# One kernel, two changes: the delta rule's norms as row factors with its heads interleaved, and the first normalisation waiting for the input alone

### What is the reference?

```python
# first block: layer norm, then attention of 16 heads with normed, rotated q and k
x = x + _L0_attn_ref(_layernorm(x, axis=-1), ...)

# tenth block (L3_attn), 8 heads of width 128
q = l2norm(silu(h @ Wq))          # x * rsqrt(sum(x * x) + 1e-6)
k = l2norm(silu(h @ Wk))
v = silu(h @ Wv)
beta = sigmoid(h @ Wb)
alpha = exp(-exp(A_log) * softplus(h @ Wa + dt_bias))
def step(Sst, inp):               # over the tokens, for each head
    Sst = Sst * a_t[..., None, None]
    kv = jnp.einsum('bhd,bhde->bhe', k_t, Sst)
    delta = (v_t - kv) * b_t[..., None]
    Sst = Sst + jnp.einsum('bhd,bhe->bhde', k_t, delta)
    o_t = jnp.einsum('bhd,bhde->bhe', q_t, Sst) * scale
o = rms_norm(o) * o_norm_w * silu(h @ Wg)
return o.reshape(b, s, H * DV) @ Wo
```

### What was edited?

In the opening the input has a counter of its own. The first phase no longer waits for loads; the first normalisation waits for the input on VectorE, for constants and weights on TensorE and ScalarE, and ScalarE makes the bf16 copies. GpSimd's small sum moves from the first phase into the one with the first projections. In the delta rule K and Q stay unscaled: the inverse squared norm of K goes into the row weights of the Gram matrix, the inverse norm of K into a factor of V, and Q's norm into the root and factor of the output's norm. The transposes and the Gram products of the next head, its decay products and its Silu move ahead; the output transposes and the output projection of a head move into the next one. The diff, cut to its core (declarations, and lines without text, are left out):

```diff
-                sp.dma_start(X[:, :, :], d["x"]).then_inc(s["loaded"], 16)
-                sp.dma_start(CS[:, 0:EARLY_C], d["consts"][:, 0:EARLY_C]).then_inc(s["loaded"], 16)
+                sp.dma_start(X[:, :, :], d["x"]).then_inc(x_loaded, 16)
+                sp.dma_start(CS[:, 0:EARLY_C], d["consts"][:, 0:EARLY_C]).then_inc(early_loaded, 16)
...
-                act.dma_start(WT[:, 0:EARLY_W], d["weights"][:, 0:EARLY_W]).then_inc(s["loaded"], 16)
+                act.dma_start(WT[:, 0:EARLY_W], d["weights"][:, 0:EARLY_W]).then_inc(early_loaded, 16)
                 act.dma_start(RW[:, 0:EARLY_R], d["rows"][0:1, 0:EARLY_R].broadcast_to([P, EARLY_R]))\
-                   .then_inc(s["loaded"], 16)
+                   .then_inc(early_loaded, 16)
                 act.dma_start(WT[:, EARLY_W:], d["weights"][:, EARLY_W:]).then_inc(rest_loaded, 16)
...
-            @block.vector
-            def _(dve):
-                dve.wait_ge(s["loaded"], 64)
-                for dst, name in ((identb, "ident"), (causalb, "causal"), (strictb, "strict"),
-                                  (upperb, "upper"), (onesb, "ones")):
-                    dve.tensor_copy(dst[:, :], cst(name)).then_inc(s["made"], 1)
-                dve.memset(idle[:, :], 0.0).then_inc(s["made"], 1)
-                dve.wait_ge(s["made"], 6)
...
                 pool.wait_ge(s["zeroed"], 4)
-                pool.tensor_tensor(first_sum[:, :], first_sum[:, :], first_sum[:, :], ALU.mult).then_inc(s["zeroed"], 1)
+                pool.memset(idle[:, :], 0.0).then_inc(s["zeroed"], 1)
...
                 @block.vector
                 def _(dve):
+                    if opening:
+                        dve.wait_ge(x_loaded, 16)
                     norm_factors(dve, Chain(dve, s["stat"]), s["rooted"], src, eps, rms, counted)
...
                 @block.tensor
                 def _(pe):
-                    busy(pe, 7, 6)
-                    if not counted:
-                        pe.wait_ge(s["stat"], TILES)
-                        busy(pe, 7, 5)
-                    pe.wait_ge(s["stat"], (1 if counted else 2) * TILES)
-                    busy(pe, 7, 3)
+                    if opening:
+                        pe.wait_ge(early_loaded, 48)
+                    else:
+                        busy(pe, 7, 6)
+                        if not counted:
+                            pe.wait_ge(s["stat"], TILES)
+                            busy(pe, 7, 5)
+                        pe.wait_ge(s["stat"], (1 if counted else 2) * TILES)
+                        busy(pe, 7, 3)
                     for t in range(TILES):
                         pe.wait_ge(s["normed"], t + 1)
                         pe.transpose(PS[:, t // 4, (t % 4) * P:(t % 4 + 1) * P], dst[:, t, :], ident)\
                           .then_inc(s["turned"], 1)
+                    if opening:
+                        pe.wait_ge(s["cast"], 5)
                     busy(pe, 7, 4)
...
                 @block.scalar
                 def _(act):
+                    if opening:
+                        act.wait_ge(early_loaded, 48)
+                        for to, name in ((identb, "ident"), (onesb, "ones"), (causalb, "causal"), (strictb, "strict"),
+                                         (upperb, "upper")):
+                            act.activation(to[:, :], cst(name), ACT.Copy).then_inc(s["cast"], 1)
                     act.activation(idle[:, :], idle[:, :], ACT.Sqrt)
...
+        def token_qk(wq, wk, wv, rotate_norm, factor, beside=None):
...
             va = BIG[3][:, 512:512 + G]
             rs = BIG[3][:, 768:768 + G]
             wide = lambda a: a.unsqueeze(2).broadcast_to([P, G, HD])
-            with phase("made", "copied", "vec", "rooted", "ready", "turned", "evac", "twice", "vmade", "vevac") as (block, s):
...
-            FRONT, REST = 5, 20
+            gram_bank = lambda h: 4 if h == 0 else 6
...
@@ -1803,12 +1816,17 @@
                         if t >= 2:
                             waits(pe, h)("silued", t - 1)
+                        elif h > 0:
+                            waits(pe, h)("decayed", t + 1)
                         pe.matmul(PS[:, 6 + t % 2, :], HT[:, t * P:(t + 1) * P], W4[:, bass.ts(h, HALF)],
                                   start=True, stop=True).then_inc(s["projected"], 1)
...
                     def pairs(h):
-                        waits(pe, h)("silued", TILES)
+                        if h == 0:
+                            waits(pe, h)("silued", TILES)
+                        else:
+                            waits(pe, h - 1)("attn", 1)
                         for n, (left, right) in enumerate((("tri_inc", GS), ("tri_str", GU))):
...
+                    def turn(h):
+                        waits(pe, h)("silued", TILES)
+                        first = 0 if h == 0 else 6
                         for t in range(TILES):
-                            mm = pe.transpose(square(t // 4, t), SIL[:, t, 1, :], ident)
+                            mm = pe.transpose(square(first + t // 4, t), SIL[:, t, 1, :], ident)
                         mm.then_inc(s["turned"], 1)
-                        at("tcopied", 1)
-                        at("q_scaled", 1)
-                        for g in range(2):
-                            feature_products(4 + g, KH, KH, g).then_inc(s["gram"], 1)
+                        if h > 0:
+                            waits(pe, h - 1)("wcopied", 2)
                         for t in range(TILES):
                             mm = pe.transpose(square(2 + t // 4, t), SIL[:, t, 0, :], ident)
                         mm.then_inc(s["turned"], 1)
+                    def gram(h):
+                        waits(pe, h)("tcopied", 1)
+                        for g in range(2):
+                            feature_products(gram_bank(h) + g, KH, KH, g).then_inc(s["gram"], 1)
+                    def turn_out(h):
+                        if h < H - 1:
+                            waits(pe, h + 1)("tcopied", 2)
+                        for g in range(2):
+                            waits(pe, h)("onormed", g + 1)
+                            for t in range(4 * g, 4 * g + 4):
+                                mm = pe.transpose(square(2 + g, t), OO[:, t, :], ident)
...
+                    def project_out(h):
+                        for g in range(2):
+                            waits(pe, h)("ocopied", g + 1)
+                            for t in range(4 * g, 4 * g + 4):
+                                mm = pe.matmul(square(4 + g, t), tiles(OX)[:, t, :], WO[:, bass.ts(h, P)],
+                                               start=True, stop=True)
+                            mm.then_inc(s["out"], 1)
...
+                    def head(h, more):
+                        at = waits(pe, h)
+                        if h > 0:
+                            turn_out(h - 1)
+                        else:
+                            at("tcopied", 1)
...
                             mm.then_inc(s["other"], 1)
+                        if h > 0:
+                            project_out(h - 1)
                         at("decayed", 2)
                         at("tcopied", 2)
+                        at("lower", 2)
                         for g in range(2):
                             mm = feature_products(6 + g, KH, QH, g)
...
+                                elif h > 0:
+                                    waits(pe, h - 1)("added", g + 1)
                                 products(4 + g, XX, YY, g).then_inc(s["t_corrected"], 1)
                                 if l < LV - 1:
                                     products(2 + g, YY, XX, g).then_inc(s["x_corrected"], 1)
+                            if l == 2 and more:
+                                pairs(h + 1)
+                        at("scaled", 1)
...
                         if more:
-                            at("attn", 1)
-                            for t in range(3):
+                            for t in range(4):
                                 project_tile(h + 1, t)
                         for g in range(2):
                             at("zcopied", g + 1)
                             at("wcopied", g + 1)
                             wide_products(4 + g, WW, tiles(ZZ), g).then_inc(s["vmade"], 1)
                         if more:
-                            project_tile(h + 1, 3)
-                            project_tile(h + 1, 4)
+                            for t in range(4, TILES):
+                                project_tile(h + 1, t)
                         at("attn_masked", 1)
                         for g in range(2):
                             at("delta", g + 1)
                             wide_products(g, AT, tiles(ZZ), g).then_inc(s["mixed"], 1)
...
                         if more:
-                            for t in range(5, TILES):
-                                project_tile(h + 1, t)
-                            pairs(h + 1)
...
+                            turn(h + 1)
```

(179 more changed lines are left out.)

6 lines of the change are left out of this document (removed).

### What did one profiled run look like?

The page is one execution under the profiler, slowest core; times in us unless marked ns, Lnnn a source line. Parts: engine busy times, 40 slices in busy tenths (PEclk is TensorE's granted clock), DMA queues, the critical chain, the costliest instruction groups (busy, mean ns, idle before and its releaser), DMA issues. The chain is left out here.

```text
span 1501.3 us, 32559 instructions
## 1 busy us (share of the span) xinstructions
PE 1156.8 (77%) x13682; PEld 772.0 (51%) x13682; DVE 800.4 (53%) x2069; ACT 548.1 (37%) x940; POOL 280.5 (19%) x269
## 2 busy tenths in 40 slices
PE   3688899888887777782758769579888888978851
PEld 2356444465564443561635527437676666775621
DVE  4767333475575443464136674355556655563757
ACT  2345323254452223351324402144444444433540
POOL 0211000022020000023312005523333323220200
PEclk9799899999999998995789999789999999989985
DMA  5300577100000000004110214210000000000000
GB/s 200 135 2 3 132 197 195 43 2 2 2 3 1 2 2 2 0 2 146 52 42 2 84 54 128 62 63 2 2 3 2 2 2 2 2 2 0 2 1 15
DMA packets 31266, 59.80 MB, mean 40 GB/s; under 512 B 4456, under 2 KB 19432, under 8 KB 30768
## 3 DMA queue, kind: packets, MB, share of 16 engines
q1 hardware_dynamic: 25872, 46.52, 10.7%
q10 hardware_dynamic: 2688, 6.70, 1.2%
q0 software_dynamic: 2560, 4.49, 1.0%
HBM read 52.42 MB, written 9.77 MB: 41 GB/s over the span
## 5 line engine op out<-in xcount | busy, mean ns | idle before, releaser
L300 PE MATMUL PS<-identb,onesb 128*128 128x512 bf16 x481 | 138.4, 431 | 109.1 <-PEq L166 59.1
L670 POOL TENSOR_TENSOR BIG<-KT,CS 128x512 f32<-128x512 f32 x64 | 64.4, 1039 | 513.3 <-SPq L166 405.8
L300 PEld LDWEIGHTS PS<-identb,onesb 128*128 128x128 bf16 x481 | 47.8, 108 | 173.7 <-issue 108.7
L764 DVE TENSOR_REDUCE BIG<-PS 128x16 f32<-128x1024 f32 x64 | 78.3, 1224 | 67.2 <-PE PS L711 65.3
L810 ACT ACTIVATE BIG<-BIG 128x1024 f32<-128x1024 f32 x64 | 67.6, 1057 | 72.1 <-DVE BIG L765 72.1
L1521 DVE TENSOR_TENSOR BIG<-BIG 128x1024 f32<-128x1024 f32 x32 | 39.2, 1226 | 79.1 <-ACT BIG L1513 66.6
L737 PE MATMUL PS<-VD,BIG 128*64 128x18 f32 x2048 | 71.4, 212 | 11.9 <-ACT BIG L804 10.9
L765 DVE TENSOR_TENSOR BIG<-PS,BIG 128x1024 f32<-128x1024 f32 x64 | 78.3, 1224 | 2.2
L737 PEld LDWEIGHTS PS<-VD,BIG 128*64 128x64 f32 x2048 | 66.7, 138 | 22.8 <-issue 18.9
L804 ACT ACTIVATE BIG<-PS 128x512 f32<-128x512 f32 x128 | 69.5, 595 | 19.7 <-PE PS L724 18.3
L724 PE MATMUL PS<-CS,BIG 128*128 128x128 f32 x512 | 68.1, 276 | 0.9 <-ACT BIG L810 0.9
(11 more groups left out here) (441 smaller groups left out, 2458.6 us busy)
## 6 DMA issues: line engine op xcount, KB each, us to landing
BIG<-gates_dram SPq DMA_DIRECT2D x64, 256.0 KB, 4.3
BIG<-L2f_w_dram SPq DMA_DIRECT2D x48, 128.0 KB, 3.4
WT<-weights_dram ACTq DMA_DIRECT2D x1, 4685.5 KB
BIG<-L0f_w_dram SPq DMA_DIRECT2D x16, 256.0 KB, 3.3
BIG<-L1f_w_dram SPq DMA_DIRECT2D x16, 256.0 KB, 5.4
BIG<-L3a_w_dram SPq DMA_DIRECT2D x1, 2048.0 KB, 7.5
xs_dram<-slots_dram SPq DMA_DIRECT2D x1, 1300.0 KB, 13.2
EXTRA<-xs_dram SPq DMA_DIRECT2D x15, 81.2 KB, 2.2
```

The lines of the kernel that those rows point to most:

```text
L300: pe.matmul(PS[:, bank, :].rearrange("p (r k) -> p r k", r=4), onesb[:, :], identb[:, :].unsqueeze(1).broadcast_to([P, 4, P]), start=True, ...
L670: pool.tensor_tensor(KM[t], KT[:, t * P:(t + 1) * P].unsqueeze(1).broadcast_to([P, GROUPS, P]), cst("gmask").unsqueeze(2).broadcast_to([P, ...
L764: c.step(dve.tensor_reduce(m, S, AX.X, ALU.max))
```

### How fast was the old version?

| what | us |
|---|---|
| time, median of 3 runs (lowest, highest) | 1503.64 (1503.53, 1507.11) |
| the profiled execution's own time | 1503.12 |
| its span | 1501.3 |
| TensorE matmuls busy | 1156.8 (77%) |
| VectorE busy | 800.4 (53%) |
| ScalarE busy | 548.1 (37%) |
| GpSimd busy | 280.5 (19%) |

### Faster or slower?

New time over old: 0.9935, so faster.

The changed kernel takes 1497.66 us (median of 10 runs, 1492.24 to 1502.50) beside 1506.71 us for the kernel before (median of 10 runs, 1502.22 to 1510.18): a ratio of 0.9935, 95% interval 0.9914 to 0.9956. It is faster, by 9 us where 24 was forecast, and the range given ended at 1491.

The account below looks back on a forecast made before the run. It took the opening's wait for GpSimd's sum and each head's chain to its first level as bounds: 4.5 us from the opening, 17.5 from seven heads, about 2 from the first head, 24 in all, giving 1479.6 us, range 1466 to 1491.

Parts of the forecast that it names:

- The opening: Start of the kernel: first normalisation's root at about 10.8 us against 16.96, 6 us earlier; 4.5 us gained after 1.5 taken back.
- The term taken back: Opening: without its filler matmuls TensorE may run the first projections at the low clock; 1.5 us taken off the gain.
- The delta rule's heads: Delta rule: first level 4.7 us earlier, 2.5 us left per head after what is given back, 17.5 us in seven heads.
- The step that failed: Each head, mask steps to first level: 21.4 to 25.3 us, with other transposes 0.8, output projection 2.0, inner products 1.15.
- the clock: TensorE ahead of the mask steps, granted 0.53 there: less idle, it might keep its clock and more would be won.
- The last Silu: Each head: ends 9.2 us after the projections begin instead of 12.2.
- The price inside the level loop: Each head: given back are 1.94 us for pair products inside the level loop and 0.3 us for the values' scaling.
- The first head: Delta rule, first head: gains about 2 us, counted beside the 17.5 us of seven heads.
- The way in which it could have become slower: Delta rule: in-order queues tie neighbouring heads together, a head grows by 2.5 us, about 1515 us; slower given 0.03.

### Why was the prediction wrong?

The forecast was 24 us less, 4.5 from the opening and 19.5 from the delta rule; 9 us less was measured, and the range was missed. The measured gain is the opening's: with it alone the kernel took 1498.92 us, and with the new delta rule alone 1506.89 us, 1.0008 of the kernel before. The delta rule gained nothing, mainly because TensorE ran at half its clock behind a long wait that the new order made.

**The opening was right, and a little better.** The root of the first normalisation was to come 6 us earlier, with 1.5 taken back for a low TensorE clock. The root came at 10.52 us against 16.96. The first projections began at 15.56 us against 21.85, and the matmuls behind them at 19.20 against 25.50. Over all profiled executions these matmuls began at 19.20 to 20.35 us with the new opening and at 24.83 to 25.50 with the old one, 4.5 to 6.3 us earlier. The term taken back was too large: in the changed kernel the low clock showed only in the transposes and the four filler matmuls (1.73 us against 1.03); in two other executions it reached the first projections and cost them 0.8 and 1.0 us. With the opening's part of the change alone the kernel took 0.9952 of the kernel before (0.9921 to 0.9982).

**The delta rule's heads did not get shorter; this is where the forecast broke.** A head was to fall from 44.3 to 41.8 us and was 44.76. The forecast had the first level of products begin 25.3 us after the projections instead of 30.0; it began at 28.2 (1117.80 to 1145.96). The step that failed is the one from the mask steps to that level: it summed the transposes of the mask step, the output projection and the inner products at their durations at full clock (0.8, 2.0 and 1.15 us), 3.9 us together. They took 5.78 us. The reordering puts K's transposes and Gram products early, and TensorE then waits 3.50 us in one piece for the output norm, where before it had two waits of 1.76 and 1.72 us with transposes between. Behind the wait the granted clock is 0.51, which is 1.2 GHz, for 8.9 us, where before it was 5.8 us; the output projection takes 3.72 us instead of 2.01, and each half of the mask step's transposes 1.12, which at full clock takes 0.68. The forecast named the clock but gave it the wrong sign: it hoped that TensorE would be less idle there.

**The main cause of the missing gain is that clock.** With the three waits of the changed kernel filled by matmuls that nobody reads, and nothing else altered, TensorE's clock stands at 1.00, the same way from the mask steps to the first level takes 3.68 us, and every full head takes 42.65 us. The delta rule's stage, from the copy of the gate logits to the last head's output root, then takes 346.9 us. The new order took 362.2 and 360.7 us in two executions without fillers, the old one 359.2 and 360.8. On the means, the stage missed its forecast by 21 us (1.5 longer where 19.5 less was forecast), and the clock accounts for 14.6 of them. In the medians the fillers show as 1489.28 against 1497.66 us, 0.9871 (0.9810 to 0.9932) and 0.9935 (0.9914 to 0.9956) of the kernel before; these intervals just overlap, as the rest of the program varies by up to 12 us, and the stage's own marks are the firmer evidence.

With only the longest wait filled, two heads took 42.65 us and four 44.23 to 44.29, and the difference was the output projection, 2.05 us in the one and 3.61 in the other. The kernel before also ran below its full clock, but lost less: its heads took 43.55 us with its waits filled, 44.18 without. So the new order is worth 0.9 us a head when both have their clock, and the clock takes 2.1 us from it and 0.6 from the old order. The Trainium skill, in "TensorE: Matmul & The Clock Gate", "What's actually happening", says that "the default state is throttled, and activity releases the throttle"; by that rule, the trace agrees: 0.51 behind the wait, 1.00 with the three waits filled. Why the clock fell in some heads and not in others with the same waits stays open: the first full head of the kernel before kept it, with waits of 1.77 and 1.72 us, and the next five did not.

| kernel | median us | ratio to the kernel before | six full heads, mean us | delta rule's stage us |
|---|---|---|---|---|
| before | 1506.71 | 1 | 44.18 | 359.23 |
| opening changed alone | 1498.92 | 0.9952 | 44.35 | 360.75 |
| delta rule changed alone | 1506.89 | 1.0008 | 44.65 | 360.68 |
| before, waits filled | 1505.08 | 0.9970 | 43.55 | 355.68 |
| changed | 1497.66 | 0.9935 | 44.79 | 362.23 |
| changed, longest wait filled | 1493.17 | 0.9891 | 43.71 | 356.46 |
| changed, three waits filled | 1489.28 | 0.9871 | 42.65 | 346.90 |
| the same, values scaled later | 1479.22 | 0.9808 | 42.16 | 343.39 |

Heads and stage are those of each kernel's one profiled execution. Each ratio is to the kernel before in the same rounds, whose median was between 1506.71 and 1510.57 us.

**The last Silu was placed 0.9 us too early.** It was to end 9.2 us after the projections began and ended at 10.1 (1127.92). In the old order two groups of products for V, of 1.96 us each, stood among the projections, and the last Silu ended at 12.15; in the new order one does, which takes 2.0 us off and not 3.0. VectorE's squares wait for that Silu and the output statistics for the squares, so the output norm, forecast to end at 18.1, ended at 19.05 (1136.85). At full clock a head took 42.65 us where 41.8 was forecast, so 0.85 too long. In seven heads that makes an estimated 6 us, which with the 14.6 of the clock is nearly the whole 21.

**The price inside the level loop was right in sum.** Two pieces of work moved into the loop over the levels: the products that make the next head's decays, forecast at 1.94 us, and VectorE's scaling of the values, forecast at 0.3; from the first level to the next projections the head takes 16.60 us instead of 14.29, so 2.3. The scaling alone is 0.5 of it: with three waits filled and the scaling moved two levels later, heads fell from 42.65 to 42.16 us. It ran 2.15 us beside GpSimd's masks and 1.23 us without them. The Trainium skill, in "GPSIMD Engine Reference", "Specifications", has GpSimd's SBUF interfaces shared with VectorE, in contention with VectorE instructions that read two inputs from SBUF, as this scaling does; by that rule, the trace agrees.

**The first head gained its 2 us, and they do not show at its mark.** From the copy of the gate logits to its first level it took 27.30 us against 29.33 before (27.05 against 29.80 in the kernels with one half changed). But it pays the price inside the level loop as well: from that level to its Silu table load 13.41 us against 10.70. So its stretch was 0.7 us longer, 40.71 against 40.03. The last head is one of the seven that were to gain ahead of their first level: that way took 31.51 us from the last table load against 33.67, 2.2 less where 4.7 was forecast; 0.8 was given back behind it, and the stretch gained 1.4.

**The way in which it could have become slower**, heads tied together by the in-order queues, is real but small: the output statistics wait for the next head's last Silu, the products for its decays stand in the loop, and the delta rule's part alone gives 1506.89 us, 1.0008 of the kernel before (0.9974 to 1.0043). The fillers, which leave every queue's order as it is, took 14 to 15 us off the stage; the order of the queues is not the main cause.

### What carries over to other kernels?

When a reordering gathers an engine's short waits into one long wait, price what follows on TensorE at both clock levels, and read the granted clock of that stretch before summing durations from it. Once the path runs through matmuls, matmuls that nobody reads, put into the wait, can be worth more than the reordering: here 14 to 15 us of a stage of some 362, against nothing. Compare a stage by its own marks when the rest of a program varies more from run to run than the change is worth.

### What did the runs show of the hardware that was not expected?

- Where the clock falls once in each head, heads of different work came to nearly the same length. The six full heads before took 43.53 (granted clock 1.00, without a filler), 44.26, 44.30, 44.32, 44.32 and 44.34 us; those after took 45.55, 45.00, 44.76, 44.57, 44.47 and 44.42; with the opening alone they ended at 44.36 and with the delta rule alone at 44.40. With all their long waits filled they were equal from the first on, and different between kernels: 43.55, 42.65, 42.16 us. It looks as if the chain and the moments at which the clock changes settle into step, so that a shorter chain would pay nothing until the fall itself is gone. That reading is not shown; no run tested it.
- The same code elsewhere ran at another clock in another execution: from 340 to 620 us the granted clock was 0.96 in the changed kernel's profiled execution and 0.89 in that with three waits filled, which reached the delta rule 10.9 us later.
- GpSimd's first arithmetic of 128x4 ran 10.2 us after the engine was free in the kernel before. Moved one phase later, it ran 19.74 us after the last instruction ahead of it, and 8 us after its own phase began (15.5 to 23.57).
